# First layer's setup work on VectorE reordered in a fused three-layer image kernel

**Profile.** How to read it: one execution, slowest core, us unless ns; L and a number is a source line. 1 busy time by engine, 2 the same in 40 slices (tenths; PEclk the granted TensorE clock), 3 DMA queues, 4 the chain that set the end, 5 groups by cost and what they waited for, 6 DMA issues and landing times.

```text
span 2180.4 us, 58942 instructions
## 1 busy us (share of the span) xinstructions
PE 2058.7 (94%) x21208; PEld 1568.1 (72%) x21208; DVE 1662.6 (76%) x5220; ACT 1681.9 (77%) x3329; POOL 1274.1 (58%) x1576
## 2 busy tenths in 40 slices
PE   5899999999999999999999999999999999999974
PEld 3677777767777776777777777777777777777753
DVE  7677877878777777877878777777877878777752
ACT  2678888878788787878878788787878878788862
POOL 5246666646665655655656566655656655656564
PEclk8999999999999999999999999999999999999986
DMA  1111111111111111111111111111111111111110
GB/s 46 32 26 49 43 43 41 44 35 46 42 44 41 40 50 37 45 41 41 40 39 47 41 45 40 41 44 42 45 41 41 44 46 35 47 42 42 33 37 25
DMA packets 76359, 89.65 MB, mean 41 GB/s; under 512 B 20624, under 2 KB 55440, under 8 KB 76048
## 3 DMA queue, kind: packets, MB, share of 16 engines
q1 hardware_dynamic: 76048, 85.48, 14.6%
HBM read 18.29 MB, written 16.78 MB: 16 GB/s over the span
## 4 chain that ended last, share of the span: by engine, by line
PE 87%; DVE 5%; issue 2%; ACT 2%; POOL 1%; SPq 1%; DMA 1%; POOLq 0%; ACTq 0%; DVEq 0%
PE ps L1066 20%; PE ps L951 12%; PE ps L953 11%; PE ps L952 11%; PE ps L1162 10%; PE ps L1130 6%; PE ps L1023 5%; PE ps L1112 4%; PE ps L1078 2%; PE ps L1182 1%; PE ps L1013 1%; SPq L357 1%; ACT hid L622 1%; DMA ptbd<-et 1%; DVE res L680 1%
## 5 line engine op out<-in xcount | busy, mean ns | idle before, releaser
L1066 PEld LDWEIGHTS ps<-vg,p 128*128 128x128 f32 x4096 | 529.0, 192 | 46.7 <-ACT p L570 7.8
L1066 PE MATMUL ps<-vg,p 128*128 128x129 f32 x4096 | 546.7, 277 | 0.1
L766 DVE TENSOR_REDUCE cm<-ps 128x1 f32<-128x512 f32 x512 | 344.6, 684 | 147.5 <-PE ps L1023 145.3
L570 ACT ACTIVATE p<-ps 128x512 f32<-128x512 f32 x512 | 304.9, 595 | 124.5 <-PE ps L953 124.2
L563 ACT ACTIVATE ps<-shift 128x512 f32<-128x512 f32 x512 | 302.7, 596 | 10.3
L425 POOL TENSOR_TENSOR rstd<-veps,halfpow 128x4 f32<-128x4 f32 x256 | 269.7, 1054 | 38.7 <-DVE veps L820 38.7
L423 POOL TENSOR_SCALAR nmean<-mv 128x4 f32<-128x4 f32 x256 | 67.5, 264 | 372.2 <-DVE mv L813 372.2
L1162 PE MATMUL ps<-w,hid 128*128 128x128 f32 x2048 | 243.2, 277 | 10.7 <-ACT hid L622 10.7
L1162 PEld LDWEIGHTS ps<-w,hid 128*128 128x128 f32 x2048 | 233.6, 192 | 18.9 <-ACT hid L622 18.9
L951 PE MATMUL ps<-qgh,hh 128*128 128x512 f16 x512 | 197.5, 386 | 39.1 <-issue 37.1
L953 PE MATMUL ps<-qgh,hl 128*128 128x512 f16 x512 | 196.8, 384 | 0.0
(11 more groups left out here) (190 smaller groups left out, 5389.0 us busy)
## 6 DMA issues: line engine op xcount, KB each, us to landing
ptbd<-et SPq DMA_DIRECT2D x512, 64.0 KB, 2.0
x_sb<-in_x SPq DMA_DIRECT2D x32, 512.0 KB, 3.5
kbd<-kk SPq DMA_DIRECT2D x512, 32.0 KB, 2.0
out_y<-o_sb SPq DMA_DIRECT2D x64, 256.0 KB, 2.3
e<-in_w_t SPq DMA_DIRECT2D x1, 256.0 KB, 3.5
w<-in_w_t SPq DMA_DIRECT2D x1, 256.0 KB, 3.4
hid<-in_in_w_t SPq DMA_DIRECT2D x1, 192.0 KB, 2.4
hid<-in_qkv_w_t SPq DMA_DIRECT2D x1, 128.0 KB, 3.4
```

The lines of the kernel that those rows point to most:

```text
L570: sc.activation(p32[:, c % PRING, :], bank("st", c), ACT.Exp, scale=C ** -0.5).then_inc(s["p_made"], 1)
L766: v_.reduce_max(cm[:, c // 2, c % 2:c % 2 + 1], bank("max", c), X).then_inc(s["max_out"], 1)
L1066: last = mm(ps[:, b, at:at + PVW], p32[:, c % PRING, part], vg32[:, j, :], start=j == 0 and q % 2 == 0, stop=j == MT - 1, skip_group_check ...
```

**Timings so far.**

| what | value |
|---|---|
| median of three runs | 2178.14 us |
| profiled execution, its own time | 2182.18 us |
| its span | 2180.4 us |
| TensorE (PE) busy | 2058.7 us (94%) |
| VectorE (DVE) busy | 1662.6 us (76%) |
| ScalarE (ACT) busy | 1681.9 us (77%) |
| GpSimd (POOL) busy | 1274.1 us (58%) |
| PE share of the chain that ended last | 87% |

**Reference program.**

```python
def _L0_conv_ref(x, gn_w, gn_b, qkv_w, qkv_b, proj_w, proj_b):
    h = _group_norm(x, gn_w, gn_b).reshape(B, C, H * W)
    qkv = jnp.einsum('oc,bcn->bon', qkv_w, h) + qkv_b[None, :, None]
    q, k, v = jnp.split(qkv, 3, axis=1)
    attn = jax.nn.softmax(jnp.einsum('bcn,bcm->bnm', q, k) * scale, axis=-1)
    h = jnp.einsum('bcm,bnm->bcn', v, attn)
    h = jnp.einsum('oc,bcn->bon', proj_w, h) + proj_b[None, :, None]
    return x + h.reshape(B, C, H, W)

x = _L0_conv_ref(x, ...)
t = _to_tokens(x)
t = t + _L1_attn_ref(_ln_t(t), ...)   # windows of 32, LayerNorm, ReLU feed-forward, LayerNorm
t = t + _L1_ffn_ref(_ln_t(t), ...)    # input and kernel rounded to float8_e4m3
```

**Change tried.** The row `vb_full` (the value bias in every column, 128 x 128) is no longer made on VectorE from a tile of ones: TensorE's product reads the bias column with a broadcast. The two sums that read the products (`setup_sums`) now run after the first image's ninth row maximum, and the rest of the setup after its second `maxima` instead of its first. The memset of the ones goes, and semaphore counts follow.

```diff
-                for tile, value in ((vg32[:], 1.0), (ones, 1.0)):
-                    g.memset(tile, value).then_inc(s["const_made"], 1)
+                g.memset(vg32[:], 1.0).then_inc(s["const_made"], 1)
...
-            def setup_rest():
+            def setup_sums():
 
                 dve.wait_ge(s["weights_in"], 16 * 18)
-                dve.wait_ge(s["const_made"], 6)
-                dve.wait_ge(s["const_mask"], 4)
-                link(v_.tensor_scalar(vb_full, ones, col(VB), None, ALU.mult))
-                halves(Q, RQ)
-                halves(K, RK)
                 dve.wait_ge(s["rest_mm"], 1)
                 link(v_.tensor_tensor(rows[:, BO, :], ps[:, 6, P:2 * P], rows[:, BO, :], ALU.add))
                 link(v_.tensor_tensor(cols[:, B1F:B1F + FT], ps[:, 7, 0:FT], cols[:, B1:B1 + FT], ALU.add))
+
+            def setup_rest():
+
+                halves(Q, RQ)
+                halves(K, RK)
                 halves(V, RV)
                 halves(OUT, ROUT)
...
             def row_max(kind, img, c):
                 dve.wait_ge(s["max_mm"], upto(img, c + 1, per=2 * MT))
                 v_.reduce_max(cm[:, c // 2, c % 2:c % 2 + 1], bank("max", c), X).then_inc(s["max_out"], 1)
+                if isinstance(img, int) and img == 0 and c == MT:
+                    setup_sums()
...
                 v_.reduce_max(cmax[:], cm[:, HT * c:HT * (c + 1), :], X).then_inc(s["cmax_made"], 1)
-                if isinstance(img, int) and img == 0 and c == 0:
+                if isinstance(img, int) and img == 0 and c == 1:
                     setup_rest()
...
                     mm(ps[:, 7, f:f + 1], w1raw[:, P * f:P * (f + 1)], col(LN1B), start=True, stop=True)
-                pe.wait_ge(s["setup_dve"], SETUP_FIRST + 1)
-                mm(ps[:, 6, P:2 * P], vb_full, wraw[:, ROUT, :], start=True, stop=True).then_inc(s["rest_mm"], 1)
+                mm(ps[:, 6, P:2 * P], col(VB).to_broadcast([P, P]), wraw[:, ROUT, :], start=True, stop=True).then_inc(s["rest_mm"], 1)
...
 SETUP_FIRST = 1 + 3 + 3
-SETUP_PSUM = SETUP_FIRST + 1 + 4 + 2
+SETUP_PSUM = SETUP_FIRST + 2
```

More of the change, by code:

```diff
@@ L245, in build @@
         rows_q, rows_k = z[:, 0, 0:P], z[:, 0, P:2 * P]
-        ones = res[:, 0, 0, :]
-        vb_full = res[:, 0, 1, :]
         ps = ctx.enter_context(nc.psum_tensor("ps", [P, 8, HALF], F32))
@@ L547, in vg @@
                 if isinstance(img, int) and img == 0 and c == 0:
-                    act.wait_ge(s["const_made"], 6)
+                    act.wait_ge(s["const_made"], 5)
                 if due(value := upto(img - 1, 2 * MT, per=2 * MT)):
@@ L596, in v @@
                 if isinstance(img, int) and img == 0:
-                    act.wait_ge(s["const_made"], 6 + 2 * (1 + HEADS + HT))
+                    act.wait_ge(s["const_made"], 5 + 2 * (1 + HEADS + HT))
                 src = bank("v", h).rearrange("p (b c) -> p b c", c=2 * HD)
@@ L1029, in turn_shift @@
                 if isinstance(img, int) and img == 0 and c == 0:
-                    pe.wait_ge(s["const_made"], 6)
+                    pe.wait_ge(s["const_made"], 5)
                     for b in ST_BANKS:
@@ L1195 @@
 SETUP_FIRST = 1 + 3 + 3
-SETUP_PSUM = SETUP_FIRST + 1 + 4 + 2
-SETUP_STEPS = SETUP_PSUM + 4 + 1 + 1 + 2 + 2 + 2 + 1 + 1 + 1 + 1 + 1 + 1 + 1 + 1 + 2
+SETUP_PSUM = SETUP_FIRST + 2
+SETUP_STEPS = SETUP_PSUM + 4 + 4 + 1 + 1 + 2 + 2 + 2 + 1 + 1 + 1 + 1 + 1 + 1 + 1 + 1 + 2
 def kernel(**inputs):
```

**Predicted.** VectorE was taken to bound the start, before about 70 us. Waits of 12.1 us go and 8.0 us of setup return: -4.1 us, or 0.2%, giving 2174 us, range 2169.5 to 2179.5.

**Outcome.** Run time stayed within half a per cent, down by 0.35%.

The kernel after takes 2176.79 us (median of 20 runs), the kernel before 2181.74 us (median of 20 runs beside them). The ratio is 0.9965, with a 95% interval of 0.9949 to 0.9982: faster by 4 to 11 us. The ratio leaves out one slow execution of each kernel (2409.95 us after, 2220.02 us before) and isn't the quotient of the two medians, which is 0.9977.

A forecast was written before the change was run, and what follows sets the result against it.

The forecast's parts named there:

- The row waits for the memsets: At the start: VectorE's 14.10 us multiplication making the bias row, ending at 37.04 us, was taken to have waited for GpSimd's memsets.
- Two waits go, 12.1 us: At the start: TensorE's 10.3 us wait for the bias row and 1.8 us for a row maximum go, all on the path.
- a possible extra: At the start: an earlier rise of TensorE's clock may give back as much as the sums cost, 0.5 us.
- The moved setup isn't hidden, 8.0 us: Ahead of the second image's group-normalisation moments: the moved setup, without the two sums, returns 8.0 us to the path.
- The two sums ahead of the first product with the values may cost 0.5 us: At TensorE's first product with the values: the two sums now ahead of it may cost 0.5 us more.
- The feared case: At the start: memsets hold the sums until 36.96 us, taking back about 5 us, and TensorE's clock restarts low; 2181 us.
- Its second half: After the moved setup: TensorE starts again at a low clock after a pause of 8 us, costing 1 or 2 us.
- From the start to the end: After about 70 us: TensorE is busy without a break, so the start's gain or loss should reach the end unchanged.

**Why the prediction was right, and what it didn't see.**

The prediction was 2174 us, 4.1 us (0.2%) below before, as the sum of 12.1 us of TensorE's waits that go and 8.0 us of setup that come back. Measured were 2176.79 us against 2181.74 us, a ratio of 0.9965 (0.9949 to 0.9982), and in a second comparison 0.9981 (0.9955 to 1.0007). The main cause: the change takes a hold of VectorE by GpSimd's memsets, and the 10.3 us that TensorE waited for it, out of the first 60 us, and puts 8.0 us of setup back on the path a little later. The second image's second maxima (the step in which VectorE joins the row maxima of the second half of that image, and the landmark used below) come at 108.56 us instead of 114.72 in the first profiles. Of these 6.2 us, 0.6 arose ahead of the change. Counted from the last eight products of TensorE that the change leaves alone, the landmark comes after 83.3 us instead of 88.9, and after 83.7 in a second profile of after: the change gains 5.2 to 5.6 us against an execution of before with the hold.

*The row waits for the memsets.* The prediction took the 14.10 us of the multiplication that makes the bias row for a wait for GpSimd's memsets. Right. With the row gone and GpSimd stopped for the setup, the first operation in its place, a cast, took 0.23 us; with the row's multiplication gone and the memsets left, the cast behind it took the hold over, 13.90 us, and the ratio was 0.9993. The Trainium skill ("SBUF — State Buffer", section "Who interferes with whom") says that a cast or tensor_scalar can take the port pair which VectorE shares with GpSimd and that one of the two then fully blocks, while a tensor_tensor with both inputs in SBUF contends only with a GpSimd operation that reads SBUF. The traces agree on the kinds: a sum of two rows ran in 0.29 us beside the memsets, a cast right behind it was held.

*Two waits go, 12.1 us.* These are TensorE's waits of 10.3 us for the row and of 1.8 us for a row maximum behind the setup. Right as a mechanism, a little small in the profile: up to the first image's second maxima 13.8 us went. Of the 1.7 us more, 0.6 arose ahead of the change. The rest fits TensorE's clock, which was 0.50 of full speed from 37 to 41 us before, when it took up work again, and 1.00 at the same work after; the prediction had named that as a possible extra.

*The moved setup isn't hidden, 8.0 us.* Right: in its new place, right ahead of the second image's moments, it ran from 45.09 to 53.11 us, and TensorE's wait for the moments grew from 1.72 to 9.73 us. With the same setup behind the second image's group variance, that wait was 1.73 us again, and the landmark came 5.0 us earlier (78.3 instead of 83.3, counted as above).

*The two sums ahead of the first product with the values may cost 0.5 us.* Right: that product waited 0.31 us for them, and memsets ran without holding them. The feared case, in which the sums are held until 37 us, didn't come. Its second half did: behind the wait of 9.73 us TensorE worked at 1.2 GHz until 62.6 us. It cost little against before, whose clock was at 1.2 GHz from 61.7 to 68.5 us: TensorE was 5.8 us ahead of before when it took up work and 5.9 when both were at 2.4 GHz again.

*What it didn't see.* It took a hold of 14.10 us for a property of the kernel before. In another execution of the same kernel the row lasted 0.70 us. VectorE then got in where one memset gave way to the next, and TensorE, instead of 10.3 us for the row, waited 6.75 us for a row maximum behind a setup stretched by the memsets. Counted as above, the landmark came after 84.6 us there: against such an execution the change gains only 0.9 to 1.3 us. That the one profile behind the prediction showed the long hold was luck for its sum. How often before is held long can't be told from two profiles, so the mean gain was never fixed by one trace.

*From the start to the end.* The prediction took it that TensorE is busy without a break after 70 us, so that the start's gain reaches the end unchanged. The gain does reach the end, but TensorE's clock lies on top of it. In the first pair of profiles the 6.2 us had shrunk to 0.9 us at the last image's second maxima (2061.26 against 2062.13 us). In the trace's clock records, the stretches at 1.2 GHz between the two landmarks add up to 34.1 us in after and 23.9 us in before; at half the speed, 10.2 us more of them cost 5.1 us by estimate, and 5.3 are to be explained. Over all thirteen profiles, which are of ten kernels, the way from the second image's landmark to the last image's took 1937.0 to 1959.6 us; less half of its time at 1.2 GHz (3.4 to 47.8 us), it took 1934.6 to 1936.5 us. So no change of the start made the rest longer or shorter by more than some 2 us, and the clock accounts for what differs.

The stretches at 1.2 GHz come with pauses of TensorE of 2.7 to 3.4 us, for which the profile names no releaser and which come every two images, some 130 us apart, twelve times in an execution. In the first profile of before the clock fell at six of the twelve, in the first of after at eight, in the second of before at one. TensorE's timeline of before, and its busy times from 447 to 454 us with a granted clock of 0.53:

```profile
448.32 0.61 PE L951 MATMUL ps<-qgh,hh 128*128 128x512 f16 x1 [3.36 <-issue]
```

```profile
447.00:454.00 7.00, 5.68 (x23) 3.13 (x24) 1.86 (x5) 2.32 (x3) 1.58 (x2) 0.53 0.19 59
```

The second profile of before, with its 3.4 us at 1.2 GHz, gained 4.2 us up to the second image and 9.8 more up to the last, with a span of 2162.7 us. The kernel was the same. So executions of one kernel differ by 10 us through the clock, and a gain of 4 to 6 us can be read from the landmarks of a trace but hardly from one execution. Why the clock falls at one pause and not at the next is open. That the change itself brings more of it isn't seen over many executions: their mean granted clock was 0.981 and 0.980 after (19 and 12 executions), 0.979 to 0.980 before (three sets of 19 to 35).

*What would have been better.* The 8 us need not come back. With 23 steps of the setup in the 6.6 us which VectorE has free behind the first maxima, GpSimd's memsets stopped for that time, and the last three steps behind the group variance, the landmark came after 76.2 us, 7.1 us sooner than after the change as made, and the kernel took 2170.44 us, ratio to before 0.9952 (0.9925 to 0.9978), beside 2175.96 us for the change as made.

**What to carry to other kernels.**

A one-time setup is priced by two things: which steps stand behind it in its engine's list, and what another engine does meanwhile; against an execution with the hold of 14 us, moving the setup to a place with 8 us on the path gained 5.2 to 5.6 us up to the second image, putting it into a free stretch with the memsets stopped gained 12.7. An operation far longer than others of its size (14.10 us against 0.29 us for a same-sized multiplication elsewhere in the setup) waits for something that its row doesn't name, and taking it away alone hands the wait to the next one of its kind. Take a second profile before a wait of that sort goes into a sum as certain, and count the landmarks of two profiles from a point just ahead of the change: here 0.6 us of one difference and 1.5 us of another had arisen before it acts.

**What the runs showed of the hardware that was not expected.**

While GpSimd issues memsets back to back, a cast or tensor_scalar of VectorE is held until one memset gives way to the next, but not always the first time: it was passed over until the last of some 15 further memsets had ended (13.78 to 14.28 us) in four profiles, and let in after 0.70 to 1.97 us in three, with the same kernel on both sides twice. The rule of the Trainium skill ("SBUF — State Buffer", section "Who interferes with whom"), that whoever issues first has the shared pair for the whole instruction and the other blocks, would give by itself at most the 0.9 us of one memset (3.63 us for four); the measurement decides. Once VectorE was in, it stayed so: the held kinds took up to 1.1 us each, and the memsets stretched in turn, eight of them from 7.21 us in the first profile of before to 7.91 in the second:

```profile
26.43 7.91 POOL L404 MEMSET kbd<- 128x1024 f16 x8
```

With GpSimd waiting for the end of each memset, the row was let in after 0.93 us, though that was one profile only, and the runs above show that a single one doesn't prove it. What decides whether VectorE gets in stays open. The moment of its coming doesn't: in the two profiles of before it came 0.3 us behind the start of a memset both times, and was held for 14.10 us once and let in after 0.70 us once.
